# Interleaving the value projections with other TensorE work in a two-stack macaron kernel

## The chip, the cores and the metric

The kernel runs on one core of one Trainium2 chip. The metric is the device time of one execution in microseconds, as the median over runs; before the change it is 3822.61 us (three runs, 3816.11 to 3842.17). The engines are called as in the profile: PE is TensorE's matmul stream, PEld its weight loads, DVE is VectorE, ACT is ScalarE, POOL is GpSimd, SP is SyncE.

## The reference

The input x has 2048 tokens of 128 channels. Three residual blocks follow each other: a stack of six attention and feed-forward layers, a retention layer, and the same stack again with the same weights.

```python
x = x + 0.5 * ffn_ref(_layernorm(x), ...)        # six layers
x = x + attn_ref(_layernorm(x), ...)             # retention, 8 heads, group norm
x = x + 0.5 * ffn_ref(_layernorm(x), ...)        # six layers again

for i in range(DEPTH):                           # inside ffn_ref, DEPTH = 6
    x = attn_layer(shift_tokens(x), Wqkv[i], q_scale[i], k_scale[i], Wo[i]) + x
    x = ffn_layer(shift_tokens(x), ln_g[i], ln_b[i], W1[i], b1[i], W2[i], b2[i]) + x
```

attn_layer projects to 16 heads of 64 channels, divides q and k by their norms, rotates them with position tables, and attends within windows of 32 tokens and the window before. ffn_layer is a layer norm, a gated GELU of width 341 and a projection back.

## The kernel before, in words

Everything is fp32. A tile is 128 tokens, so a layer has 16 tiles and a stack 96. The stack runs as a software pipeline of slots: slot c starts tile c, and in the same slot works on tiles c-1 to c-5 in their later steps. For every fourth slot a group of 512 tokens (4 tiles) is in the feed-forward part, in the slots with c mod 4 = 0 (ffn_centre), 1 and 2 (ffn_up) and 3 (ffn_up, ffn_down and the residual). The function slot is written out once per engine, and in it the order of each engine's work is written by hand. The engines are kept in step by semaphores: each operation waits for the counts it needs and raises one when it is done. Slots 0 to 11 are written out, slots 12 to 91 are five iterations of a hardware loop over 16 slots (all_slots), and slots 92 to 103 are written out again. This holds for both stacks.

The steps that the change and the prediction touch, for one tile:

- project_qk(k), k = 0 to 3 (L809): a projection of the tile with quarter k of the q and k weights into bank k mod 2 of QA. It waits until rotate(k-2) on DVE has freed the bank. square(k) on ACT (L434), rotate(k) on DVE (L590, L595) and square_sum(k) (L603) follow.
- qk_transpose(lag, k) (L893): four 128x128 transposes of the normalised tile into TB, evacuated by qk_out (L448) to QT or KT. Number 3 comes two slots after its tile, and its evacuation is what scores wait for.
- scores (L907 for the mask, L916 for 64 small products), then maximum and subtraction on DVE (L664, L668), Exp on ACT (L495), and p_transpose (L852) with p_out (L460) on ACT.
- project_v(w), w = 0 to 3 (L869): the values of window w of a tile four slots back. Each is four products of 128 rows by 32 columns on four column tiles of the array (tile_position=(0, 32 * q)), all for 512 output columns, into bank w mod 2 of VS. In the profile one fp32 product is two matmuls, so one project_v is 8 matmuls. v_out(w) (L454) on ACT evacuates it; project_v(2) and (3) wait for v_out(0) and (1).
- attend (L828): column-tiled products of the probabilities with V for the tile five slots back; ACT copies the result to ON (L482), out_transpose (L836) turns it with one transpose, and the residual on DVE (L622) adds it to the stream.

The residual is the last step of a DVE slot, except for the feed-forward work of some slots, and waits for the out_transpose that PE issues in its next slot. At the end of a loop body DVE passes it before it branches back.

Around the value projections PE's order in a slot is: project_qk(0), attend, p_transpose(4, 1), project_v(0), project_v(1), out_transpose, project_qk(1), qk_transpose(1, 0), qk_transpose(1, 1), project_v(2), project_v(3), project_qk(2), project_qk(3), qk_transpose(2, 3), scores, qk_transpose(1, 2), p_transpose(3, 0), with the feed-forward steps between them.

Of the kernel before, what the change touches and what calls it, by code (L numbers as in the profile page):

```python
# [27 lines left out]
def by_tile(per, n, it, add=0):  # L28
    v = per * n + add
    return v if it is None else it * (TPL * per) + v  # L30
# [7 lines left out]
def by_layer(per, n, it, add=0):  # L38
    v = per * n + add
    return v if it is None else it * per + v  # L40
# [7 lines left out]
def after(engine, sem, per, m, k, it, s):  # L48

    if it is None and m >= (s + 1) * TILES:  # L50
        m, k = (s + 1) * TILES - 1, per - 1
    need(engine, sem, by_tile(per, m, it, k + 1))


def build_macaron(nc, x, w_qk, w_vt, w_out, q_rows, w1, w2, prm_ffn, w_ret, gn, tables, consts, mask_n, ident,
# [5 lines left out]
    with ctx:  # L61
# [123 lines left out]
        def live(c, lag, it):  # L185
            return it is not None or 0 <= c - lag < TILES
# [239 lines left out]
        def _(ac):  # L426
            def slot(c, it, s):
# [3 lines left out]
                def square(k):  # L431
                    ac.wait_ge(s_qk, by_tile(4, n, it, k + 1))
                    need(ac, s_red, by_tile(4, n, it, k - 1))
                    nc.scalar.activation(SQ[:, k % 2, :], QA[:, k % 2, :], ACT.Square).then_inc(s_sq, 1)  # L434

                def qk_out(lag, k):
                    m = n - lag
                    j = m % 4
                    if k < 3:
                        ac.wait_ge(s_tt, by_tile(3, m, it, k + 1))  # L440
                    else:
                        ac.wait_ge(s_tt3, by_tile(1, m, it, 1))
                    after(ac, s_st, 1, m - 2 if k % 2 == 0 else m - 3, 0, it, s)
                    lo = 4 * (k // 2)
                    src = TB[:, (0, 1, 1, 0)[k], :].rearrange("p (a n) -> p a n", n=P)
                    dst = QT[:, m % 2, lo:lo + 4, :] if k % 2 == 0 else \
                        KT[:, lo:lo + 4, WIN + j * P:WIN + (j + 1) * P]
                    nc.scalar.activation(dst, src, ACT.Copy).then_inc(s_te if k < 3 else s_te3, 1)  # L448

                def v_out(w):  # L450
                    m = n - 4
                    ac.wait_ge(s_vp, by_tile(4, m, it, w + 1))
                    after(ac, s_o, 1, m - 3, 0, it, s)
                    nc.scalar.activation(V4[:, m % 4, w, :], VS[:, w % 2, :], ACT.Copy).then_inc(s_ve, 1)  # L454
# [40 lines left out]
                    nc.scalar.activation(Z[:, m % 2, :], Z[:, m % 2, :], ACT.Exp, scale=8.0).then_inc(s_ex, 1)  # L495
                if live(c, 1, it):
                    qk_out(1, 0)
                    qk_out(1, 1)
                if live(c, 4, it):
                    v_out(2)  # L500
                if live(c, 0, it):
                    square(2)
                if live(c, 4, it):
# [290 lines left out]
        def _(pe):  # L794
            mm = nc.tensor.matmul

            def slot(c, it, s):
# [35 lines left out]
                def out_transpose():  # L833
                    m = n - 5
                    pe.wait_ge(s_oe, by_tile(1, m, it, 1))
                    nc.tensor.transpose(TB[:, 1, 0:P], ON[:, m % 2, :], IDF).then_inc(s_ot, 1)  # L836
# [19 lines left out]
                def project_v(w):  # L856
                    m = n - 4
                    j = m % TPL
                    if j == 0 and w == 0:
                        pe.wait_ge(s_mw, by_layer(16, m // TPL, it, 16))  # L860
                    if w < 2:
                        if edge:
                            after(pe, s_ve, 4, n - 5, 2 + w, it, s)
                        after(pe, s_z, 1, n - 3, 0, it, s)
                    else:
                        after(pe, s_ve, 4, m, w - 2, it, s)
                    a = j * P + w * WIN
                    for q in range(4):
                        last = mm(VS[32 * q:32 * q + 32, w % 2, :], Y[:, a:a + WIN], MW[:, q, :], start=True,  # L869
                                  stop=True, tile_position=(0, 32 * q), skip_group_check=True)  # L870
                    last.then_inc(s_vp, 1)

                def qk_transpose(lag, k):
                    m = n - lag
                    pe.wait_ge(s_qn, by_tile(4, m, it, k + 1))
                    if k == 0:
                        if edge:
                            after(pe, s_te, 3, n - 2, 0, it, s)
                            after(pe, s_te3, 1, n - 3, 0, it, s)
                        after(pe, s_pe, 2, n - 4, 1, it, s)  # L880
                    elif k == 1:
                        if edge:
                            after(pe, s_te, 3, n - 2, 2, it, s)
                        after(pe, s_res, 1, n - 5, 0, it, s)
                    elif k == 2:
                        pe.wait_ge(s_te, by_tile(3, m, it, 2))
                    else:
                        if edge:
                            after(pe, s_pe, 2, n - 4, 1, it, s)
                            after(pe, s_te3, 1, n - 3, 0, it, s)  # L890
                        after(pe, s_te, 3, n - 1, 0, it, s)
                    for b in range(4):
                        last = nc.tensor.transpose(TB[:, (0, 1, 1, 0)[k], b * P:(b + 1) * P],  # L893
                                                   QN[:, m % 2, k, b * P:(b + 1) * P], IDF)
                    last.then_inc(s_tt if k < 3 else s_tt3, 1)
# [49 lines left out]
                def ffn_down(m):  # L945
                    w = HCH[m][1]
                    if m == 0:
                        if up2_g % NG == 0:
                            pe.wait_ge(s_w2, by_layer(16, s * DEPTH + up2_g // NG, it, 16))
                        pe.wait_ge(s_h, by_group(3, s * GROUPS + up2_g, it, 3))  # L950
                    last = mm(FB[:, 1, :], W2[0:w, m, :], HB[0:w, m, :], start=(m == 0), stop=(m == 2))  # L951
                    if m == 2:
                        last.then_inc(s_dn, 1)
# [18 lines left out]
                if live(c, 4, it):  # L972
                    p_transpose(4, 1)
                    project_v(0)
                    project_v(1)
                if live(c, 5, it):
                    out_transpose()
                if live(c, 0, it):
                    project_qk(1)
                if live(c, 1, it):  # L980
                    qk_transpose(1, 0)
                    qk_transpose(1, 1)
                if live(c, 4, it):
                    project_v(2)
                    project_v(3)
                if live(c, 0, it):
                    project_qk(2)
                if up2_g is not None:
                    ffn_down(0)
                if live(c, 0, it):  # L990
                    project_qk(3)
                if up2_g is not None:
# [194 lines left out]
```

## Time and profile before

| what | value |
|---|---|
| median of three runs | 3822.61 us |
| the profiled execution, device time | 3842.17 us |
| its span, first to last instruction | 3840.4 us |
| mean granted clock of TensorE | 0.950 |
| PE busy | 3503.5 us (91%) |
| PE weight loads busy | 1890.2 us (49%) |
| DVE busy | 2839.2 us (74%) |
| ACT busy | 2381.7 us (62%) |
| POOL busy | 2295.0 us (60%) |

Busy time is the time in which an engine has an instruction running. Matmuls are pipelined, so each one's shown duration reaches into the next; what a block of matmuls costs is the distance from its first start to the first start of the next block. A granted clock of 1.0 is 2.4 GHz, 0.5 is 1.2 GHz. Most of the span is the two stacks, about 100 to 1812 us and 2100 to 3800 us; between them lies the retention layer, where PE is less busy.

### The profile page before, as it was taken

How to read it: one execution, taken by the hardware profiler on the slowest of the kernel's cores; microseconds unless marked ns; L12 is line 12 of the kernel's file. 1: busy time of each engine (PE TensorE's matmuls, PEld its weight loads, DVE VectorE, ACT ScalarE, POOL GpSimd, SP SyncE). 2: the span in 40 equal slices, each digit the busy share in tenths (PEclk: the TensorE clock that was granted, in tenths of full speed). 3: DMA queues.
4: the chain of work that ended last, by engine and by line, in shares of the span. 5: the costliest groups of instructions: out<-in, count | busy, mean ns of one | idle time of the engine just before them, and what ended most of it. 6: DMA issues, size and time to landing. Idle time of an engine off the chain costs nothing.

```text
span 3840.4 us, 129350 instructions
## 1 busy us (share of the span) xinstructions
PE 3503.5 (91%) x51660; PEld 1890.2 (49%) x51660; DVE 2839.2 (74%) x6058; ACT 2381.7 (62%) x4153; POOL 2295.0 (60%) x2171
## 2 busy tenths in 40 slices
PE   3799999999999999999676899999999999999997
PEld 2355555545545545554343455555545545545553
DVE  1788878878878878886324888878878878878883
ACT  1566766766766766766202567667667666666674
POOL 0676766667667667664001766766667666666661
PEclk6899999999999999999667999999999999999998
DMA  5000000000000000000000000001001001001000
GB/s 179 10 14 22 22 15 22 22 15 22 22 15 23 20 15 23 22 10 19 35 0 3 10 13 23 22 15 32 13 14 34 11 14 34 11 14 34 13 5 12
DMA packets 50171, 83.78 MB, mean 22 GB/s; under 512 B 7168, under 2 KB 37120, under 8 KB 47232
## 3 DMA queue, kind: packets, MB, share of 16 engines
q1 hardware_dynamic: 49536, 75.05, 6.2%
q8 instruction: 431, 7.06, 0.7%
q14 instruction: 204, 1.67, 0.1%
HBM read 67.69 MB, written 7.34 MB: 20 GB/s over the span
## 4 chain that ended last, share of the span: by engine, by line
PE 81%; issue 10%; DVE 4%; ACT 3%; DMA 1%; POOL 1%; SPq 0%; DVEq 0%; ACTq 0%; POOLq 0%
PE VS L869 18%; PE QA L809 17%; PE TB L828 10%; PE TB L893 9%; PE VS L916 7%; PE TB L852 5%; PE FB L942 3%; PE FB L943 3%; PE FB L951 3%; PE VS L907 2%; ACT KT L448 1%; PE TB L836 1%; PE FB L927 1%; PE FB L932 1%; DMA KT<-in_w_out 1%
## 5 line engine op out<-in xcount | busy, mean ns | idle before, releaser
L330 POOL TENSOR_TENSOR QN<-T 128x512 f32<-128x512 f32 x768 | 979.3, 1275 | 715.8 <-DVE T L595 715.8
L337 POOL TENSOR_TENSOR QN<-QN,RR 128x512 f32<-128x512 f32 x768 | 801.7, 1044 | 308.6 <-DVE RR L616 308.6
L809 PE MATMUL QA<-WQ,Y 128*128 128x512 f32 x1536 | 810.0, 625 | 66.9 <-DVE Y L681 26.1
L869 PE MATMUL VS<-MW,Y 128*32 128x512 f32 x6144 | 738.7, 598 | 2.8 <-DVE Z L668 2.8
L434 ACT ACTIVATE SQ<-QA 128x512 f32<-128x512 f32 x768 | 458.7, 597 | 285.8 <-PE QA L809 252.9
L595 DVE TENSOR_TENSOR T<-QA,TAB 128x256 f32<-128x256 f32 x1536 | 571.0, 412 | 4.4 <-issue 4.4
L590 DVE TENSOR_TENSOR T<-QA,TAB 128x512 f32<-128x512 f32 x768 | 522.9, 681 | 48.8 <-issue 21.6
L622 DVE TENSOR_TENSOR Y<-TB,Y 64x128 f32<-64x128 f32 x384 | 111.0, 289 | 568.2 <-PE TB L836 565.5
L454 ACT ACTIVATE V<-VS 128x512 f32<-128x512 f32 x768 | 461.1, 600 | 90.0 <-PE VS L869 89.4
L603 DVE TENSOR_REDUCE SSQ<-SQ 128x8 f32<-128x512 f32 x768 | 486.7, 675 | 0.0
L893 PEld LDWEIGHTS TB<-CST,QN 128*128 128x128 f32 x3072 | 358.4, 142 | 238.3 <-issue 189.6
L893 PE MATMUL TB<-CST,QN 128*128 128x128 f32 x3072 | 447.8, 278 | 15.1 <-POOL QN L337 14.4
L346 POOL TENSOR_TENSOR Z<-Z,RC 128x512 f32<-128x512 f32 x384 | 394.3, 1048 | 109.7 <-DVE RC L648 109.7
L809 PEld LDWEIGHTS QA<-WQ,Y 128*128 128x128 f32 x1536 | 265.2, 201 | 361.7 <-DVE T L595 214.5
L828 PEld LDWEIGHTS TB<-V,PT 128*32 128x32 f32 x12288 | 332.9, 112 | 157.0 <-issue 85.4
L448 ACT ACTIVATE QT<-TB 128x512 f32<-128x512 f32 x384 | 228.0, 594 | 282.7 <-PE TB L893 277.6
L828 PE MATMUL TB<-V,PT 128*32 128x128 f32 x12288 | 386.9, 279 | 3.7 <-ACT QT L448 3.5
L869 PEld LDWEIGHTS VS<-MW,Y 128*32 128x32 f32 x6144 | 160.4, 109 | 297.0 <-issue 294.0
L448 ACT ACTIVATE KT<-TB 128x512 f32<-128x512 f32 x384 | 231.9, 604 | 117.7 <-PE TB L893 117.7
L916 PEld LDWEIGHTS VS<-KT,QT 64*32 64x32 f32 x24576 | 255.2, 105 | 92.6 <-issue 92.2
L916 PE MATMUL VS<-KT,QT 64*32 64x64 f32 x24576 | 288.7, 226 | 8.8 <-issue 8.7
L664 DVE TENSOR_REDUCE MX<-VS 128x8 f32<-128x512 f32 x384 | 245.1, 678 | 33.9 <-PE VS L916 32.7
(154 smaller groups left out, 4316.7 us busy)
## 6 DMA issues: line engine op xcount, KB each, us to landing
TAB<-in_tables SPq DMA_DIRECT2D x192, 128.0 KB, 2.1
WQ<-in_w_qk SPq DMA_DIRECT2D x48, 256.0 KB, 3.2
MW<-m_dram SPq DMA_DIRECT2D x12, 1024.0 KB, 4.9
m_dram<-QN SPq DMA_DIRECT2D x6, 1024.0 KB, 4.9
W1R<-in_w SPq DMA_DIRECT2D x12, 341.0 KB, 3.4
KT<-in_w_vt SPq DMA_DIRECT2D x6, 512.0 KB, 5.8
KT<-in_w_out SPq DMA_DIRECT2D x6, 512.0 KB, 6.6
W<-in_w SPq DMA_DIRECT2D x12, 192.0 KB, 2.3
```

The source lines that it names most:

```text
L330: po.tensor_tensor(QN[:, n % 2, k, :], T1[:, k, :], T2[:, k, :], ALU.add).then_inc(s_add, 1)
L337: po.tensor_tensor(heads(QN[:, m % 2, k, :]), heads(QN[:, m % 2, k, :]), RR[:, m % 2, 8 * k:8 * k + 8].unsqueeze(2).to_broadcast([P, 8, DH ...
L448: nc.scalar.activation(dst, src, ACT.Copy).then_inc(s_te if k < 3 else s_te3, 1)
L454: nc.scalar.activation(V4[:, m % 4, w, :], VS[:, w % 2, :], ACT.Copy).then_inc(s_ve, 1)
L590: nc.vector.tensor_tensor(heads(T1[:, k, :]), heads(QA[:, b, :]), tab[:, 0:DHEAD].unsqueeze(1).to_broadcast([P, 8, DHEAD]), ALU.mult)
L595: ins = nc.vector.tensor_tensor(t2[:, :, half, :], q2[:, :, 1 - half, :], tab[:, DHEAD + 32 * half:DHEAD + 32 * half + 32].unsqueeze(1).to ...
L603: nc.vector.tensor_reduce(SSQ[:, n % 2, 8 * k:8 * k + 8], heads(SQ[:, k % 2, :]), AX.X, ALU.add)\
L809: mm(QA[:, k % 2, :], Y[:, j * P:(j + 1) * P], WQ[:, k, :], start=True, stop=True).then_inc(s_qk, 1)
L828: last = mm(TB[32 * w:32 * w + 32, 1, 0:P], PT[:, m % 2, b, 32 * w:32 * w + 32], v, start=(b == 0), stop=(b == CH - 1), tile_position=(0, ...
L869: last = mm(VS[32 * q:32 * q + 32, w % 2, :], Y[:, a:a + WIN], MW[:, q, :], start=True, stop=True, tile_position=(0, 32 * q), skip_group_c ...
L893: last = nc.tensor.transpose(TB[:, (0, 1, 1, 0)[k], b * P:(b + 1) * P], QN[:, m % 2, k, b * P:(b + 1) * P], IDF)
L916: last = mm(bank[32 * w:32 * w + 32, :, ch, :], QT[r, m % 2, ch, w * WIN:(w + 1) * WIN], KT[r, ch, a:a + 2 * WIN].rearrange("p (a k) -> p ...
```

## The change

The two pairs of value projections on PE are pulled apart. project_v(1) comes after out_transpose, qk_transpose(1, 1) after project_v(2), and project_v(3) after project_qk(2) and, in slots with c mod 4 = 3, after ffn_down(0). On ACT v_out(2) comes ahead of qk_out(1, 1). No operation is added or removed, and no wait is changed.

```diff
@@ -495,9 +495,10 @@
                 if live(c, 1, it):
                     qk_out(1, 0)
-                    qk_out(1, 1)
                 if live(c, 4, it):
                     v_out(2)
+                if live(c, 1, it):
+                    qk_out(1, 1)
                 if live(c, 0, it):
                     square(2)
@@ -972,21 +973,24 @@
                 if live(c, 4, it):
                     p_transpose(4, 1)
                     project_v(0)
-                    project_v(1)
                 if live(c, 5, it):
                     out_transpose()
+                if live(c, 4, it):
+                    project_v(1)
                 if live(c, 0, it):
                     project_qk(1)
                 if live(c, 1, it):
                     qk_transpose(1, 0)
-                    qk_transpose(1, 1)
                 if live(c, 4, it):
                     project_v(2)
-                    project_v(3)
+                if live(c, 1, it):
+                    qk_transpose(1, 1)
                 if live(c, 0, it):
                     project_qk(2)
                 if up2_g is not None:
                     ffn_down(0)
+                if live(c, 4, it):
+                    project_v(3)
                 if live(c, 0, it):
                     project_qk(3)
```

The line numbers of PE's functions grow by one and those of PE's slot by up to four. PE's row at the first pair, in a slot with c mod 4 = 1 inside the loop, before the change (L836 is out_transpose; one row L869 with x4 is one project_v; REGISTER_ALU rows compute what a wait compares with):

```order
L852 MATMUL TB<-CST,Z 128x128 x4
L869 MATMUL VS<-MW,Y 32x512 x8
L836 MATMUL TB<-CST,ON 128x128
L45 REGISTER_ALU
L809 MATMUL QA<-WQ,Y 128x512
```

The same place on PE after the change:

```order
L853 MATMUL TB<-CST,Z 128x128 x4
L870 MATMUL VS<-MW,Y 32x512 x4
L837 MATMUL TB<-CST,ON 128x128
L870 MATMUL VS<-MW,Y 32x512 x4
L45 REGISTER_ALU
L810 MATMUL QA<-WQ,Y 128x512
```

The transpose of the attention output now stands between the two halves. PE's row at the second pair, same slot, before (L893 with x8 is qk_transpose(1, 0) and (1, 1)):

```order
L893 MATMUL TB<-CST,QN 128x128 x8
L869 MATMUL VS<-MW,Y 32x512 x8
L45 REGISTER_ALU
L809 MATMUL QA<-WQ,Y 128x512
L45 REGISTER_ALU
L809 MATMUL QA<-WQ,Y 128x512
L45 REGISTER_ALU
L893 MATMUL TB<-CST,QN 128x128 x4
```

And after:

```order
L894 MATMUL TB<-CST,QN 128x128 x4
L870 MATMUL VS<-MW,Y 32x512 x4
L894 MATMUL TB<-CST,QN 128x128 x4
L45 REGISTER_ALU
L810 MATMUL QA<-WQ,Y 128x512
L870 MATMUL VS<-MW,Y 32x512 x4
L45 REGISTER_ALU
L810 MATMUL QA<-WQ,Y 128x512
L45 REGISTER_ALU
L894 MATMUL TB<-CST,QN 128x128 x4
```

One run of 8 column-tiled products became two of 4, with full-width work between and around them. ACT's row between Exp and the last evacuations, before (L448 is qk_out, L454 is v_out, L434 is square):

```order
L448 ACTIVATE QT<-TB 128x512
L440 REGISTER_ALU
L45 REGISTER_ALU
L448 ACTIVATE KT<-TB 128x4x128
L452 REGISTER_ALU
L454 ACTIVATE V<-VS 128x512
L432 REGISTER_ALU
L434 ACTIVATE SQ<-QA 128x512
L452 REGISTER_ALU
L454 ACTIVATE V<-VS 128x512
L432 REGISTER_ALU
L434 ACTIVATE SQ<-QA 128x512
```

And after:

```order
L448 ACTIVATE QT<-TB 128x512
L452 REGISTER_ALU
L454 ACTIVATE V<-VS 128x512
L440 REGISTER_ALU
L45 REGISTER_ALU
L448 ACTIVATE KT<-TB 128x4x128
L432 REGISTER_ALU
L434 ACTIVATE SQ<-QA 128x512
L452 REGISTER_ALU
L454 ACTIVATE V<-VS 128x512
L432 REGISTER_ALU
L434 ACTIVATE SQ<-QA 128x512
```

The first V evacuation of the two and the KT evacuation changed places; the rest stands as before.

## Rows read from the trace of the kernel before

**Rows 1.** The page, busy time, share of the span and instructions of each engine.
```profile
PE 3503.5 (91%) x51660; PEld 1890.2 (49%) x51660; DVE 2839.2 (74%) x6058; ACT 2381.7 (62%) x4153; POOL 2295.0 (60%) x2171
```

**Rows 2.** Windows, mid-stack: length, busy of PE, PEld, DVE, ACT, POOL; PEclk, DMA, GB/s.
```profile
600.00:900.00 300.00, 287.90 (x4502) 155.06 (x4504) 237.92 (x517) 203.80 (x356) 201.00 (x190) 0.98 0.07 19
```

**Rows 3.** Who waited for whom: us in total, times, longest.
```profile
DVE Y L622 <- PE TB L836: 565.5, 192, 9.0
...
PE VS L907 <- ACT KT L448: 73.4, 102, 1.0
...
PE QA L809 <- DVE T L595: 25.2, 18, 2.6
```

**Rows 4.** Timeline of PE, a slot with c mod 4 = 1: start, us, instructions.
```profile
946.82 0.66 PE L852 MATMUL TB<-CST,Z 128*128 128x128 f32 x4
947.41 1.92 PE L869 MATMUL VS<-MW,Y 128*32 128x512 f32 x16
949.26 0.33 PE L836 MATMUL TB<-CST,ON 128*128 128x128 f32 x1
949.43 1.02 PE L809 MATMUL QA<-WQ,Y 128*128 128x512 f32 x2
950.29 1.04 PE L893 MATMUL TB<-CST,QN 128*128 128x128 f32 x8
951.26 1.92 PE L869 MATMUL VS<-MW,Y 128*32 128x512 f32 x16
953.11 1.98 PE L809 MATMUL QA<-WQ,Y 128*128 128x512 f32 x4
954.93 0.60 PE L893 MATMUL TB<-CST,QN 128*128 128x128 f32 x4
```

**Rows 5.** Timeline of PE, other neighbours in the same group of slots.
```profile
942.20 0.65 PE L893 MATMUL TB<-CST,QN 128*128 128x128 f32 x4
942.69 0.60 PE L852 MATMUL TB<-CST,Z 128*128 128x128 f32 x4
943.13 1.02 PE L932 MATMUL FB<-SQF,CST 128*128 128x512 f32 x2
...
978.30 1.02 PE L943 MATMUL FB<-XN,W 128*85 128x512 f32 x2
979.25 1.96 PE L828 MATMUL TB<-V,PT 128*32 128x128 f32 x64
```

**Rows 6.** Timeline of PEld, the weight loads of the slot of rows 4.
```profile
947.86 0.13 PEld L869 LDWEIGHTS VS<-MW,Y 128*32 128x32 f32 x4 [0.30 <-issue]
948.29 0.13 PEld L869 LDWEIGHTS VS<-MW,Y 128*32 128x32 f32 x4 [0.30 <-issue]
949.26 0.14 PEld L836 LDWEIGHTS TB<-CST,ON 128*128 128x128 f32 x1 [0.84 <-issue]
```

**Rows 7.** Timeline of PE and DVE at loop back edges, and a window there.
```profile
1142.55 1.92 PE L869 MATMUL VS<-MW,Y 128*32 128x512 f32 x16
...
1150.71 3.64 PE L809 MATMUL QA<-WQ,Y 128*128 128x512 f32 x4 [2.39 <-DVE T L595]
1154.14 1.11 PE L927 MATMUL FB<-Y,CST 128*128 128x512 f32 x2
...
1144.77 0.59 DVE L622 TENSOR_TENSOR Y<-TB,Y 64x128 f32<-64x128 f32 x2 [7.25 <-PE TB L836]
1148.19 0.69 DVE L590 TENSOR_TENSOR T<-QA,TAB 128x512 f32<-128x512 f32 x1 [2.83 <-issue]
...
2565.05 2.38 PE L809 MATMUL QA<-WQ,Y 128*128 128x512 f32 x4 [1.26 <-DVE T L595]
...
1151.00:1154.20 3.20, 3.20 (x5) 1.08 (x5) 3.20 (x7) 1.08 (x2) 3.20 (x3) 0.50 0.02 5
```

**Rows 8.** Timeline of ACT, a slot with c mod 4 = 0: the square and the key evacuation.
```profile
938.41 0.60 ACT L434 ACTIVATE SQ<-QA 128x512 f32<-128x512 f32 x1
939.60 0.60 ACT L448 ACTIVATE KT<-TB 128x512 f32<-128x512 f32 x1 [0.58 <-PE TB L893]
```

## The prediction

> **What bounds the kernel now.** I read the page first, then who waited for whom on TensorE, then TensorE's instructions in order of time over one group of four slots, and last the few places where it stands still. On the page TensorE (PE) is busy 3503.5 of 3840.4 us [rows 1]. In a stretch in mid-stack it is busy 287.90 of 300 us at a granted clock of 0.98, while VectorE (DVE) has 237.92, ScalarE (ACT) 203.80 and GpSimd 201.00 [rows 2]. So TensorE is the bound of both stacks. The table of its waits holds only one large entry inside the slots: the mask matmul of scores (L907) waits for the last key evacuation, 73.4 us in 102 places, about 0.7 us each [rows 3]. That wait follows directly from its own transpose and stays wherever projections of V stand. The waits for rotations (L595, 25.2 us) lie almost wholly at the back edges of the hardware loop, 8 in all (five iterations in each of two stacks).
>
> In a normal slot TensorE therefore issues back to back, and the time of a slot is the sum of the distances from one block's start to the next. These distances repeat to 0.01 us from slot to slot. Readers should subtract starts in [rows 4] and [rows 5], not read the durations, which overlap.
>
> **What the rows say of mixing.** Projections of V (L869) use a quarter of the array's columns each, four at a time; all other work beside them here uses the full array. A full 128x512 fp32 matmul pair takes 0.86 (949.43 to 950.29, [rows 4]), but 0.95 if column-tiled work follows (978.30 to 979.25, [rows 5]): entering costs 0.09. In [rows 5] four transposes take 0.44 (942.69 to 943.13), so one takes 0.11, but 0.49 directly after tiled work (942.20 to 942.69): a transpose that leaves tiled work costs 0.05. In [rows 4] four transposes between two tiled blocks take 0.59 (946.82 to 947.41), which is 0.44 + 0.05 + 0.09, so the parts add up. The lone transpose of out_transpose behind tiled work takes 0.17 (949.26 to 949.43), 0.06 over 0.11. Four projection matmuls behind tiled work take 1.82 (953.11 to 954.93) and not 1.72: leaving into a 512-wide matmul costs 0.10. Sixteen tiled matmuls take 1.85 (947.41 to 949.26); their weight loads step by 0.43 per wave of four [rows 6], so 4 x 0.43 = 1.72 is work and 0.13 is paid once per block at its end. In [rows 6] the loads of the following transpose begin only at 949.26, where its matmul begins: nothing was preloaded across the switch.
>
> By the Trainium skill, page "TensorEngine Tiling (Array Packing)", Key Properties, changing the tiling mode drains TensorE; this rule speaks against the change, and the trace agrees, with 0.95 for 0.86. The page "TensorE: Matmul & The Clock Gate", Single matmul latency, puts the part of a matmul that isn't streaming at 166 ns on a warm clock; were each of the four added switches of a slot to cost that, an estimate from this page would be 0.66 us per slot, near the sum below but not used in it.
>
> **The change, part by part.** It adds no instruction and removes none. It splits both pairs of V projections: two tiled blocks of 16 become four of 8.
>
> First pair, with out_transpose now between the halves. Before: 1.85 + 0.17 + 0.86 = 2.88 (947.41 to 950.29, [rows 4]). After: 8 tiled matmuls at 2 x 0.43 + 0.13 = 0.99; the transpose, left and entered, 0.11 + 0.06 + 0.09 = 0.26; 0.99 again; and the projection, which now itself follows tiled work, 0.86 + 0.10 = 0.96. Sum 3.20, so +0.32 to +0.33. Slots with both: tiles 5 to 99, 95 per stack, 190 in all: 190 x 0.33 = 62.7 us.
>
> Second pair. Before: 0.97 + 1.85 + 1.82 = 4.64 (950.29 to 954.93). After: transposes 0.54, V 0.99, transposes 0.49, projection 0.86 + 0.09 = 0.95, V 0.99, projection 0.97: 4.93, so +0.29. In a slot with ffn_down the down matmul takes the entering cost instead and the sum is the same. 93 such slots per stack, 186 x 0.29 = 53.9 us. Together +116.6 us, 0.62 per slot.
>
> What is late or early through it: out_transpose comes 0.86 earlier, so the residual on VectorE does too, and rotate(0) starts about 0.5 earlier (it then waits for the square on ScalarE). VectorE waits 565.5 us for it over 192 slots, 2.9 a slot [rows 3], and TensorE doesn't wait for it, so this gives nothing in a normal slot. The transpose qk_transpose(1,1) comes about 1.3 later, after its residual and its normalised tile; its evacuation is only needed a slot later. project_v(3) moves behind project_qk(2), whose bank rotate(0) has freed well before. On ScalarE v_out(2) keeps step with TensorE. v_out(3) and square(3) move later and stand ahead of the key evacuation that scores wait for. Now ScalarE stands idle 0.58 before that evacuation [rows 8]. After, square(3) ends about 0.7 after its projection, while a full FFN matmul (0.86) and the transposes (0.44) lie between projection and evacuation: about 0.6 of cover left. If it is gone, scores start later by what is missing, which is the second rival.
>
> At the 8 back edges VectorE comes late: it does the residual of the slot before at 1144.77, after TensorE's out_transpose, and only then starts the next body, 2.83 us of issue later [rows 7]. TensorE waits 2.39 us for it in the first stack, 1.26 in the second. Here out_transpose 0.86 earlier brings rotate(0) and project_qk(2) forward by 0.86, and project_v(3) fills the wait for rotate(1). From 1142.55 to 1154.14 TensorE needs 11.59 us. After, at full clock, project_qk(2) starts 7.30 behind the first V block, and 0.95 + 0.99 + 0.97 lead to 10.2: 1.4 saved. But the clock is 0.50 from 1151.0 to 1154.2 [rows 7], and if that stretch stays, project_v(3) and project_qk(3) cost 1.9 more: 0.5 lost. In the second stack the same reckoning saves 0.2. I take -0.3 a boundary in place of +0.62: 8 x 0.92 = -7.4 us.
>
> Sum: +116.6 - 7.4 = +109 us. Against the profiled execution: span 3840.4 + 109 = 3949, with 1.8 us around it 3951 (+2.8%). That execution is the slowest of the three (3842.17); on their median, 3822.61, it is 3932 us. A measurement of this kernel can tell about 1% (38 us) from no change.
>
> Bounds of the sum: the switch costs are read from the same kinds of neighbours, except a tiled block of 8, which no row of before shows. If its end cost were shared as in a block of 16, half of the 0.13 would go at each of the two added blocks: -0.13 a slot, -25 us. If the whole 0.13 were absent there it is -49 us. On the other side, a wait of 0.1 per slot that I overlook is +19 us.
>
> **The rivals.** (A) The switches are hidden (not slower). If weight loads were pulled ahead across the switch and a block's end overlapped the next block, then the four added switches would cost nothing, and only the back edges would remain: 8 x about -1.2 (the 0.86 of the earlier residual, and V work that fills the wait) = -10 us, 3813 us. Against it stand 0.95 for 0.86 and 0.59 for 0.44 in every slot. It decides for "no measurable change" if the cost falls under 0.2 us a slot, a third of what the rows give. The Trainium skill, page "TensorE: Matmul & The Clock Gate", Step-by-step, has weight loads pulled ahead of running matmuls when they target the background weight buffer; by that rule the loads at a switch would be hidden too. The trace disagrees: 0.84 us of idle weight load stand before 949.26 [rows 6].
>
> (B) The new wait takes over: v_out(3) and square(3) delay the key evacuation in the two slots of four where only FFN centre or down matmuls cover it, by up to 0.6 us. 96 x 0.6 = +58 us on top: 3990 us. For it: ScalarE is already idle only 0.58 there. Against: the square isn't before the transposes' end by my reckoning.
>
> (C) VectorE paces the kernel, and its earlier start is a gain: 0.86 x 190 = 163 us less, 3660 us plus the switches, 3776. Against it: VectorE's 79% busy [rows 2], its 2.9 us of idle before each residual [rows 3], and that TensorE has no such waits inside the slots.
>
> (D) Partial sharing: added cost near 0.3 to 0.35 per slot, as in the bounds: about 3880 us.
>
> **How the numbers follow.** Forecast (0.5 to 0.75 us a slot) 0.83; A 0.04; B 0.06; C 0.02; D 0.05. The range runs from 3900, just above D's reach, to 3965, which holds drift of the runs and a small part of B. Slower by over 1% is the forecast, B, and D: 0.94, less 0.02 for noise: 0.92. Within 1%: A and that noise, 0.05. Faster: C and an unlooked-for gain, 0.03.
>
> **What would show it.** Right: L869 in blocks of 8 with 0.99 from start to next start; the lone transpose at 0.26 between them; four slots' time up by 2.5 us; TensorE's busy time up little, idle time inside slots unchanged in the table of waits apart from weight loads. The L907 waits stay at 0.69 in some 100 places. Wrong: a V block of 8 at 0.86 (A or D); L907 waits growing or their number rising (B); L595 waits in normal slots, or slots shorter than 16 us (C); at back edges a wait for rotate(1) that remains although project_v(3) stands ahead of it.

## The result, and the profile after

The changed kernel takes 3923.66 us as the median of five runs (3919.78 to 3933.7), beside 3823.3 us for five runs of the kernel before. The ratio is 1.0256, with a 95% interval of 1.023 to 1.0282: 2.6% slower, some 100 us. The profiled execution has a span of 3915.3 us.

The page of the kernel after, the busy row, answers to [rows 1]; the window of mid-stack answers to [rows 2].

```profile
PE 3590.0 (92%) x51660; PEld 1831.4 (47%) x51660; DVE 2866.5 (73%) x6058; ACT 2413.5 (62%) x4153; POOL 2295.5 (59%) x2171
```

```profile
600.00:900.00 300.00, 287.75 (x4299) 145.33 (x4288) 232.01 (x499) 198.20 (x342) 193.69 (x183) 0.98 0.06 19
```

TensorE is as busy as before in the window, but starts 4299 matmuls in it instead of 4502. The other engines do proportionally less. The same work takes TensorE longer.

Where, the timeline of PE of the kernel after shows, in a slot with c mod 4 = 0 (columns as in [rows 4]):

```profile
725.37 0.66 PE L853 MATMUL TB<-CST,Z 128*128 128x128 f32 x4
725.96 1.06 PE L870 MATMUL VS<-MW,Y 128*32 128x512 f32 x8
726.96 0.33 PE L837 MATMUL TB<-CST,ON 128*128 128x128 f32 x1
727.21 1.07 PE L870 MATMUL VS<-MW,Y 128*32 128x512 f32 x8
728.21 1.12 PE L810 MATMUL QA<-WQ,Y 128*128 128x512 f32 x2
729.17 0.60 PE L894 MATMUL TB<-CST,QN 128*128 128x128 f32 x4
729.70 1.06 PE L870 MATMUL VS<-MW,Y 128*32 128x512 f32 x8
730.70 0.66 PE L894 MATMUL TB<-CST,QN 128*128 128x128 f32 x4
731.19 1.02 PE L810 MATMUL QA<-WQ,Y 128*128 128x512 f32 x2
732.15 1.07 PE L870 MATMUL VS<-MW,Y 128*32 128x512 f32 x8
733.14 1.13 PE L810 MATMUL QA<-WQ,Y 128*128 128x512 f32 x2
734.10 1.02 PE L928 MATMUL FB<-Y,CST 128*128 128x512 f32 x2
```

Subtract the starts. A V block of 8 takes 1.00 (725.96 to 726.96), the lone transpose between two blocks 0.25 (it was 0.17), the first pair with its neighbours 3.21 (725.96 to 729.17; 2.88 in [rows 4]), the second 4.93 (729.17 to 734.10; 4.64 in [rows 4]). The weight loads of the kernel after, in the timeline of PEld, show that nothing is preloaded across a switch:

```profile
690.19 0.14 PEld L837 LDWEIGHTS TB<-CST,ON 128*128 128x128 f32 x1 [0.84 <-issue]
690.45 0.16 PEld L870 LDWEIGHTS VS<-MW,Y 128*32 128x32 f32 x8
691.45 0.30 PEld L810 LDWEIGHTS QA<-WQ,Y 128*128 128x128 f32 x2 [0.84 <-issue]
```

At both exits from V work the loads stand idle for 0.84 us and start only with their own matmul, as at 949.26 in [rows 6]. Before, this happened at two exits from V in a slot; now at four.

The table of waits of the kernel after (us in total, times, longest) answers to [rows 3]:

```profile
DVE Y L623 <- PE TB L837: 478.6, 192, 8.5
...
PE VS L908 <- ACT KT L448: 72.7, 102, 0.9
...
PE QA L810 <- DVE T L596: 20.2, 17, 1.9
```

No new wait of TensorE's matmuls stands in it. Weight loads of V now wait for ScalarE's evacuations (106.8 us in 144 places, 2.2 us in 6 before), but the distances above show no cost of it. The one before scores is as it was, and the timeline of ACT of the kernel after shows that square(3), now later, still leaves 0.70 us of idle ahead of the key evacuation (0.58 in [rows 8]):

```profile
734.30 0.60 ACT L434 ACTIVATE SQ<-QA 128x512 f32<-128x512 f32 x1 [0.43 <-PE QA L810]
735.60 0.60 ACT L448 ACTIVATE KT<-TB 128x512 f32<-128x512 f32 x1 [0.70 <-PE TB L894]
```

At a back edge of the loop, the timelines of PE and DVE of the kernel after, and a window there, answer to [rows 7]:

```profile
1164.98 2.07 PE L810 MATMUL QA<-WQ,Y 128*128 128x512 f32 x2 [3.86 <-DVE Y L682]
1166.98 3.64 PE L829 MATMUL TB<-V,PT 128*32 128x128 f32 x64
1171.15 1.07 PE L870 MATMUL VS<-MW,Y 128*32 128x512 f32 x8
...
1178.39 1.13 PE L810 MATMUL QA<-WQ,Y 128*128 128x512 f32 x2 [1.84 <-DVE T L596]
...
1181.40 1.02 PE L928 MATMUL FB<-Y,CST 128*128 128x512 f32 x2
...
1172.51 0.59 DVE L623 TENSOR_TENSOR Y<-TB,Y 64x128 f32<-64x128 f32 x2 [7.92 <-PE TB L837]
...
1179.50:1182.50 3.00, 3.00 (x16) 1.16 (x16) 2.88 (x7) 1.68 (x3) 2.58 (x4) 1.00 0.00 0
```

The residual follows the first V block by 1.36 us (1171.15 to 1172.51) where it took 2.22 (1142.55 to 1144.77). From the first V block to the centre matmul are 10.25 us, 11.59 before. The granted clock behind the wait is 1.00 here; it was 0.50 there.

The edge is longer than this stretch, though. Ahead of it TensorE stands idle before project_qk(0), and then works at a lower clock for a while. The same place in the kernel before:

```profile
1137.58 2.07 PE L809 MATMUL QA<-WQ,Y 128*128 128x512 f32 x2 [3.53 <-DVE Y L681]
1139.58 2.45 PE L828 MATMUL TB<-V,PT 128*32 128x128 f32 x64
```

attend and the transposes behind it took 2.97 there (1139.58 to 1142.55) and take 4.17 here (1166.98 to 1171.15). From project_qk(0) to the centre matmul are 16.42 us after and 16.56 before, so at this one edge hardly anything is gained: the half clock behind the wait is gone, and there is more of it in front (a granted clock of 0.82 over those 2.97 us, 0.56 over the 4.17). What the edges give is therefore taken over all eight, further down.

The two profiled spans lie only 74.9 us apart, though the medians lie 100 apart. Most of the difference is in the retention layer between the stacks, which the change doesn't touch. A window over it, first of the kernel before, then of the kernel after:

```profile
1825.00:2150.00 325.00, 226.95 (x934) 125.12 (x940) 136.70 (x237) 74.78 (x137) 45.65 (x44) 0.70 0.04 12
```

```profile
1874.00:2182.00 308.00, 211.04 (x910) 114.93 (x908) 135.29 (x234) 74.07 (x136) 44.13 (x42) 0.75 0.04 13
```

That stretch was granted less clock in the profiled execution of before and took some 16 us longer. So times are compared as ratios of medians below, and slots by their own distances.

### The profile page after: what moved, and what is told of

Same layout as the page of the kernel before. It is cut to its first block, busy times and chain, and to the rows that moved or that the text cites. A ratio compares the mean times of both kernels' runs of the same rounds, so it can differ in the third digit from the quotient of the medians.

```text
span 3915.3 us, 129350 instructions
## 1 busy us (share of the span) xinstructions
PE 3590.0 (92%) x51660; PEld 1831.4 (47%) x51660; DVE 2866.5 (73%) x6058; ACT 2413.5 (62%) x4153; POOL 2295.5 (59%) x2171
## 4 chain that ended last, share of the span: by engine, by line
PE 83%; issue 10%; ACT 3%; DVE 2%; POOL 1%; DMA 1%; SPq 0%; DVEq 0%; ACTq 0%; POOLq 0%
PE VS L870 19%; PE QA L810 18%; PE TB L829 9%; PE TB L894 9%; PE VS L917 7%; PE TB L853 5%; PE FB L943 3%; PE FB L952 3%; PE FB L944 3%; PE VS L908 2%; ACT KT L448 2%; PE TB L837 1%; PE FB L928 1%; PE FB L933 1%; DMA KT<-in_w_out 1%
## 5 line engine op out<-in xcount | busy, mean ns | idle before, releaser
L810 PE MATMUL QA<-WQ,Y 128*128 128x512 f32 x1536 | 845.5, 634 | 59.3 <-DVE T L596 20.2
L870 PE MATMUL VS<-MW,Y 128*32 128x512 f32 x6144 | 816.3, 605 | 1.7 <-DVE Z L669 1.7
L454 ACT ACTIVATE V<-VS 128x512 f32<-128x512 f32 x768 | 458.5, 598 | 233.4 <-PE VS L870 232.5
L434 ACT ACTIVATE SQ<-QA 128x512 f32<-128x512 f32 x768 | 459.9, 599 | 198.9 <-PE QA L810 172.9
L894 PE MATMUL TB<-CST,QN 128*128 128x128 f32 x3072 | 488.6, 282 | 15.4 <-POOL QN L337 15.4
L810 PEld LDWEIGHTS QA<-WQ,Y 128*128 128x128 f32 x1536 | 240.2, 194 | 415.8 <-issue 365.6
L448 ACT ACTIVATE QT<-TB 128x512 f32<-128x512 f32 x384 | 227.5, 593 | 291.6 <-PE TB L894 291.5
L448 ACT ACTIVATE KT<-TB 128x512 f32<-128x512 f32 x384 | 230.9, 601 | 122.1 <-PE TB L894 122.1
L460 ACT ACTIVATE PT<-TB 128x512 f32<-128x512 f32 x384 | 228.3, 595 | 55.4 <-PE TB L853 55.2
```

Of the source, the lines that this page charges most:

```text
L810: mm(QA[:, k % 2, :], Y[:, j * P:(j + 1) * P], WQ[:, k, :], start=True, stop=True).then_inc(s_qk, 1)
```

## The experiments

The last column is the time of four normal slots in the middle of a stack: in each profile, the distances between the first matmuls of successive attends, the median of each of the four kinds of slot in the second stack, summed (for the kernel after the four that stand around the rows above; in the first stack gaps inside scores lengthen some of the medians). Ratios are against runs of before on the same chip.

| kernel | median us | ratio, 95% interval | four slots, us |
|---|---|---|---|
| before | 3823 | 1 | 68.19 |
| after | 3923.66 | 1.0256 (1.023 to 1.0282) | 70.68 |
| first pair split | 3874.92 | 1.0141 (1.0119 to 1.0163) | 69.53 |
| second pair split | 3885.76 | 1.0171 (1.0147 to 1.0195) | 69.57 |
| ScalarE's order alone | 3832.24 | 1.0001 (0.9984 to 1.0019) | 68.19 |
| after, project_v(3) earlier | 3920.7 | 1.0224 (1.0197 to 1.0251) | 70.67 |
| after, out_transpose tiled | 3893.48 | 1.0187 (1.0169 to 1.0206) | 69.97 |
| V next to attend | 3769.98 | 0.9859 (0.9841 to 0.9877) | 67.03 |
| same, left into a transpose | 3775.6 | 0.9852 (0.9823 to 0.9881) | see text |
| out_transpose first | 3820.49 | 0.9968 (0.9953 to 0.9983) | 68.59 |
| residual later | 4012.9 | 1.0485 (1.0467 to 1.0502) | 72.65 |
| V next to attend, residual later | 3877.58 | 1.0136 (1.0119 to 1.0153) | 69.76 |
| one V block, residual later | 3820.03 | 0.9976 (0.9966 to 0.9986) | 68.41 |
| V next to attend, room for the residual | 3756.51 | 0.9817 (0.9804 to 0.983) | 66.87 |

The theory was that each entry into and exit from column-tiled work costs a fixed time on TensorE, so that the number of V blocks decides. The rivals were a wait brought about by the later V evacuations, and the order of the work as such.

### The two halves of the change

First pair split alone, on the kernel before:

```diff
                     project_v(0)
-                    project_v(1)
                 if live(c, 5, it):
                     out_transpose()
+                if live(c, 4, it):
+                    project_v(1)
```

> The kernel before with only the first pair split: out_transpose between project_v(0) and project_v(1). Theory (each added entry into and exit out of column-tiled work costs what the neighbours showed): +0.33 us in each of 190 slots, +63 us, less about 1 us at each of 8 back edges because the residual on VectorE comes 0.86 us earlier: +53 us over before, 3876 us. Transpose between two V blocks at 0.26 us, V blocks of 8 at 0.99 us. Rival 1 (the cost comes from moving project_v(3) and v_out(3) late, not from switches): within 10 us of before. Rival 2 (cost is in the first pair alone): +100 us.

Measured 3874.92 us. Four slots cost 1.34 us more, 0.335 each, and the forecast of 3876 held.

Second pair split alone, on the kernel after:

```diff
                     project_v(0)
+                    project_v(1)
                 if live(c, 5, it):
                     out_transpose()
-                if live(c, 4, it):
-                    project_v(1)
```

> The changed kernel with the first pair put back together; only the second pair is split, with v_out(2) ahead of qk_out(1,1). Theory: +0.29 us in 186 slots, +54 us, nothing at the back edges: 3877 us, so that first and second pair add up to the whole. Rival 1 (late v_out(3) and square(3) make scores wait): the L907 waits grow over 0.69 us and the kernel is near 3920 us. Rival 2 (the switches are free, all the cost is in out_transpose's place): within 10 us of before.

Measured 3885.76 us, 65 over before where 54 was expected. Both halves together add 120 us, the whole change 100, so the halves don't simply add up. In the slots they come to 0.68 us and the whole change to 0.62, which is about 11 us over 190 slots. In half of the slots a cost stands here that the whole change doesn't have: slots with c mod 4 = 2 and 3 cost 0.40 more than before, not 0.29. Timelines of this kernel, DVE, PEld and PE, in a slot with c mod 4 = 3:

```profile
706.89 0.74 DVE L596 TENSOR_TENSOR T<-QA,TAB 128x256 f32<-128x256 f32 x2
...
707.68 0.30 PEld L810 LDWEIGHTS QA<-WQ,Y 128*128 128x128 f32 x2
...
707.69 1.12 PE L810 MATMUL QA<-WQ,Y 128*128 128x512 f32 x2
708.65 1.02 PE L952 MATMUL FB<-HB,W 128*128 128x512 f32 x2
```

rotate(0) ends at about 707.6. project_qk(2) waits for it, and its weight load can only start at 707.68, with its matmul, so that the pair takes 0.96 and not 0.86. In the kernel after, where the residual and with it rotate(0) come earlier, the same load starts 0.11 ahead of its matmul at 712.88, and the pair takes 0.86:

```profile
712.77 0.30 PEld L810 LDWEIGHTS QA<-WQ,Y 128*128 128x128 f32 x2
```

The matmul stream doesn't appear as waiting at 707.69, yet 0.10 us is gone: what only uncovers the weight load shows as a distance.

The back edges go the other way. Taken over the two slots around each edge, as further down, they give about 17 us with the first pair alone, 3 with the second and 15 with the whole change. Of the 20 us between the halves and the whole some 14 so have no place; the interval of each of the three ratios is 8 to 10 us either way.

ScalarE's part alone, on the kernel before:

```diff
                     qk_out(1, 0)
-                    qk_out(1, 1)
                 if live(c, 4, it):
                     v_out(2)
+                if live(c, 1, it):
+                    qk_out(1, 1)
```

> The kernel before with only ScalarE's part of the change: v_out(2) ahead of qk_out(1,1), TensorE's order as before. Theory: nothing on ScalarE is late enough for TensorE to wait, so no difference, within 5 us of before (3820). Rival (ScalarE's order carries part of the cost or gives something back at the back edges): more than 8 us either way.

Ratio 1.0001, and the four slots don't differ by 0.01 us. ScalarE's order carries nothing.

### Number of blocks against place, and the tiling itself

Still four V blocks, project_v(3) at another place, on the kernel after:

```diff
                     qk_transpose(1, 1)
+                if live(c, 4, it):
+                    project_v(3)
                 if live(c, 0, it):
                     project_qk(2)
                 if up2_g is not None:
                     ffn_down(0)
-                if live(c, 4, it):
-                    project_v(3)
```

> The changed kernel with project_v(3) ahead of project_qk(2): still four V blocks, at another place. Theory (it counts how many switches there are, not where): the distances of the second pair add up to the same 4.93 us, slots as in the changed kernel, back edges within 1 us each: 3921 us, within 8 us. Rival (project_v(3) behind project_qk(2) is what costs, through the bank or through square(3)): 3880 us.

Measured 3920.7 us, and 70.67 us for four slots beside 70.68. The place of that block doesn't matter.

The same order as after, but out_transpose in the tiling of its neighbours. The result is the same transpose, by four products with the identity:

```diff
-                    nc.tensor.transpose(TB[:, 1, 0:P], ON[:, m % 2, :], IDF).then_inc(s_ot, 1)
+                    for q in range(4):
+                        last = mm(TB[32 * q:32 * q + 32, 1, 0:P], ON[:, m % 2, 32 * q:32 * q + 32], IDF, start=True,
+                                  stop=True, tile_position=(0, 32 * q), skip_group_check=True)
+                    last.then_inc(s_ot, 1)
```

> The changed kernel, same order, with out_transpose written as four column-tiled products with the identity (8 matmuls of 128 columns instead of one), so that it is in the same tiling as the V blocks on both sides. It does more work: 0.21 us instead of 0.11. Theory of switches: the entry 0.09, the exit 0.06 and one block end 0.13 go, 0.10 of work comes: -0.17 us in 190 slots, -33 us, 3891 us. Rival (the cost is one of order and dependences, or of more and shorter runs, not of the array's tiling): +0.10 us a slot, +20 us, 3943 us.

Measured 3893.48 us, 30 below the kernel after with eight matmuls in place of one. Its timeline of PE at the first pair:

```profile
703.15 1.07 PE L873 MATMUL VS<-MW,Y 128*32 128x512 f32 x8
704.03 0.40 PE L838 MATMUL TB<-CST,ON 128*32 128x128 f32 x8
704.25 1.04 PE L873 MATMUL VS<-MW,Y 128*32 128x512 f32 x8
705.22 1.12 PE L810 MATMUL QA<-WQ,Y 128*128 128x512 f32 x2
```

The V block before it takes 0.88 and not 1.00, and the transposing work 0.22 and not 0.25 though it is eight matmuls. Order and dependences are as in the kernel after. What differs is the tiling, and that one transposing matmul has become eight ordinary ones. This points to the change of tiling as the cause. Switches with no transposing at them cost time too, so it isn't the transposing alone: a full 512-wide pair ahead of tiled work takes 0.95 and not 0.86 [rows 5], and one behind V takes 0.10 more in the kernel before. The next experiment puts tiled work beside tiled work without it.

The other way round, one tiled block fewer than before. attend is tiled like V, so V may follow it directly:

```diff
 # TensorE
-                    p_transpose(4, 1)
                     project_v(0)
                     project_v(1)
+                    p_transpose(4, 1)
 # ScalarE
-                    p_out(4, 1)
                     v_out(0)
                 if live(c, 0, it):
                     square(0)
                 if live(c, 4, it):
+                    p_out(4, 1)
                     v_out(1)
```

> The kernel before with project_v(0) and project_v(1) moved directly behind attend, which is column-tiled in the same way, and p_transpose(4,1) behind them (ScalarE: p_out(4,1) behind square(0)). This takes one tiled block away from every slot instead of adding two. Theory of switches: exit 0.05, entry 0.09 and one block end 0.13 go, -0.28 us in 190 slots: -53 us, 3770 us, faster than before by 1.4%. Rival (TensorE's order costs only through waits, and there are none here): no change, 3823 us. Rival (the probabilities' evacuation or the maximum on VectorE comes late): a wait before project_v(0) or qk_transpose(1,0), slower than before.

Measured 3769.98 us against a forecast of 3770: 1.4% faster than before. In its timeline of PE attend now takes 1.77 to the next start (702.90 to 704.67) and not 1.89, and the transposes behind V 0.49 and not 0.59:

```profile
702.90 1.95 PE L828 MATMUL TB<-V,PT 128*32 128x128 f32 x64
704.67 1.90 PE L869 MATMUL VS<-MW,Y 128*32 128x512 f32 x16
706.50 0.66 PE L852 MATMUL TB<-CST,Z 128*128 128x128 f32 x4
706.99 0.27 PE L836 MATMUL TB<-CST,ON 128*128 128x128 f32 x1
707.10 1.02 PE L809 MATMUL QA<-WQ,Y 128*128 128x512 f32 x2
```

A refinement leaves the second V block into a transpose. The edit is shown against the version with V next to attend; on ScalarE v_out(2) also comes ahead of qk_out(1, 1):

```diff
                     qk_transpose(1, 0)
-                    qk_transpose(1, 1)
                 if live(c, 4, it):
                     project_v(2)
                     project_v(3)
+                if live(c, 1, it):
+                    qk_transpose(1, 1)
```

> The version with V next to attend, and besides qk_transpose(1,1) moved behind project_v(3), so that the second V block is left into a transpose (0.05) and not into a projection (0.10); v_out(2) ahead of qk_out(1,1). Theory: -0.05 us in 186 slots, -9 us against the version with V next to attend: 3761 us. Rival (leaving costs the same into anything, or the later transpose makes a wait): 3770 us or more.

Measured 3775.6 us, a ratio of 0.9852 beside 0.9859, whose intervals cover each other: inconclusive as a time. In the slots the effect is there: three of the four kinds are 0.04 us shorter (17.36, 17.37 and 16.50 for 17.40, 17.41 and 16.54). The fourth kind is uneven between the stacks (15.64 and 15.89). This profile has 17.6 us of issue gaps inside scores, that of V next to attend 7.7; what sets them wasn't found.

### What VectorE's earlier residual is worth

out_transpose ahead of both V projections, on the kernel before:

```diff
                     p_transpose(4, 1)
+                if live(c, 5, it):
+                    out_transpose()
+                if live(c, 4, it):
                     project_v(0)
                     project_v(1)
-                if live(c, 5, it):
-                    out_transpose()
```

> The kernel before with out_transpose moved ahead of project_v(0), which stays together with project_v(1): VectorE's residual comes 2.0 us earlier than before and no switch is added. Theory: normal slots change by -0.02 us (the transpose leaves from full-width work, the projection behind V pays 0.10), or up to +0.1 where the copy of the attention output isn't ready in time; the gain is at the 8 back edges, where TensorE waits for rotate(0) less: 1 to 2 us each. Together -8 to -16 us, 3808 us. Rival (VectorE's earlier start is worth something in every slot): -100 us or more. Rival (the wait for the copy stands in every slot): +20 us or more.

Measured 3820.49 us, ratio 0.9968: 12 us faster, in the forecast band, but made up otherwise. The slots cost 0.10 each more, where I had reckoned -0.02: the sum left out the 0.05 by which p_transpose leaves attend, and the transpose waits a little for its copy. That is some 19 us lost. The two slots around each edge, less their 0.20 for the slots, are 2.7 us shorter in the first stack and 1.7 in the second, about 18 us over eight edges where 8 to 16 were expected. Slots and edges so cancel, and most of the 12 us isn't placed. Rival C, a gain in every slot, has no support.

If the residual is what holds VectorE at the back edge, it may be moved past it, on the kernel before:

```diff
+ # VectorE, behind rotate(0); attn_residual takes m = n - 5
+                if live(c, 5, it):
+                    ve.wait_ge(s_ot, by_tile(1, n - 5, it, 1))
+                    attn_residual(*HALVES[0])
+                    attn_residual(*HALVES[1]).then_inc(s_res, 1)
...
-                if live(c, 4, it):
-                    ve.wait_ge(s_ot, by_tile(1, n - 4, it, 1))
-                    attn_residual(*HALVES[0])
-                    attn_residual(*HALVES[1]).then_inc(s_res, 1)
```

> The kernel before with VectorE's residual of the attention moved from the end of a slot to behind rotate(0) of the next, so that VectorE doesn't wait for out_transpose before it branches back; TensorE's order as before. Theory (the other share of what the change did is that VectorE passes the back edge earlier): normal slots unchanged, TensorE's waits for rotations at the 8 back edges (2.4 and 1.3 us, and the one for rotate(1) behind it) go, 3.5 us in the first stack and 1.6 in the second: -20 us, 3803 us. Rival (the waits at back edges come from TensorE's own restart and stay): no change.

A clear miss: 4012.9 us, 4.9% slower. The table of waits of this kernel and its timeline of PE name the cause:

```profile
PE TB L894 <- DVE Y L622: 167.0, 184, 1.1
```

```profile
708.59 0.60 PE L894 MATMUL TB<-CST,QN 128*128 128x128 f32 x4
710.12 0.63 PE L894 MATMUL TB<-CST,QN 128*128 128x128 f32 x4 [0.93 <-DVE Y L622]
```

qk_transpose(1, 1) writes the bank that the residual reads, and now it waits 0.93 us in nearly every slot. By distances the slots are 1.11 us longer; the difference wasn't placed. The same with V next to attend:

> Both: V projections 0 and 1 directly behind attend, and the residual behind rotate(0). Theory (the two are independent): -53 - 20 = -73 us, 3750 us. Rival (with the switches gone VectorE or ScalarE is late): 3770 us or more.

3877.58 us, missed for the same reason: the wait is 0.5 us there (86.1 us in 182 places), and the slots are 0.68 longer than with V next to attend alone. And with all four V projections in one block behind attend, ScalarE's evacuations v_out(0) to (3) in the same order around square(0), ahead of p_out(4, 1):

```diff
                 if live(c, 4, it):
-                    p_transpose(4, 1)
                     project_v(0)
                     project_v(1)
+                    project_v(2)
+                    project_v(3)
+                    p_transpose(4, 1)
...
-                if live(c, 4, it):
-                    project_v(2)
-                    project_v(3)
```

> As the one before, and all four V projections in one block behind attend, so that one column-tiled block is left in a slot besides scores. Theory of switches: entry 0.11, block end 0.13 and exit 0.10 go once more, -0.32 us in 190 slots, -60 us: 3690 us, if nothing waits. But project_v(2) and (3) now follow so soon that they may wait 0.1 to 0.2 us each for v_out(0) and v_out(1), which would leave about 3720 us. Rival (ScalarE's evacuations can't keep up): waits of TensorE for V L454 of over 0.3 us a slot, and no gain over the one before, 3750 us.

3820.03 us where 3690 to 3720 was expected. Beside the run before it the step is 57.6 us, 0.34 in each slot. That is close to the 60 that the switches were to give, but by chance. The table of waits of this kernel has no line for the residual on the transposes any more, which alone should have given back 0.68 a slot. Another wait has come instead, for a rotation:

```profile
PE QA L807 <- DVE T L592: 58.9, 149, 1.5
```

Its timelines of PE and DVE, in a slot with c mod 4 = 0:

```profile
717.14 1.02 PE L807 MATMUL QA<-WQ,Y 128*128 128x512 f32 x2
...
718.87 1.02 PE L807 MATMUL QA<-WQ,Y 128*128 128x512 f32 x2
720.24 1.12 PE L807 MATMUL QA<-WQ,Y 128*128 128x512 f32 x2 [0.34 <-DVE T L592]
721.20 1.02 PE L925 MATMUL FB<-Y,CST 128*128 128x512 f32 x2
...
718.83 0.69 DVE L587 TENSOR_TENSOR T<-QA,TAB 128x512 f32<-128x512 f32 x1 [0.81 <-ACT SQ L434]
```

project_qk(3) needs the bank that rotate(1) reads. rotate(1) doesn't wait for the residual but for square(1) on ScalarE, which follows project_qk(1). With the second V block gone from between them, project_qk(1) and project_qk(3) are too close for that chain. From project_qk(2) to (3) are 1.37 and not 0.86, and project_qk(3) takes 0.96: 0.6 us in each of the slots with c mod 4 = 0, 1 and 2. In the slots with c mod 4 = 3, where ffn_down(0) stands between, that wait is absent, and the slot is 17.14 us beside 17.41 with V next to attend. There the saved switches show, 0.27 of the 0.32 forecast. The loads of V also wait for v_out (281.6 us in 384 places), and the matmuls hardly. In two of the other kinds of slot attend also takes up to 2.12 to the next start and not 1.77. So the forecast missed through a chain that it didn't have, project_qk(1), square(1), rotate(1), project_qk(3), and not through the evacuations of V, as its rival had it. This is read from the timelines; no run of its own tests it.

The last kernel puts the pieces together: V next to attend, the residual behind rotate(0), and qk_transpose(1, 1) behind project_v(3), so that it comes 1.85 us later and the residual has room.

> The version with V next to attend and qk_transpose(1,1) behind project_v(3), with the residual behind rotate(0). In the two versions before with that residual, TensorE waited 0.9 and 0.5 us in every slot before qk_transpose(1,1), which needs the residual to have read its bank. Theory (that wait is all that was wrong with the residual's new place): here the transpose stands 1.85 us later, so the wait is gone, and the waits for rotations at the back edges go too: 20 us below the same kernel with the residual at its old place, 3755 us, and no line for Y L622 among TensorE's waits. Rival (the back edges don't depend on the residual): 3775 us. Rival (rotate(1), now behind the residual, makes project_qk(3) wait): waits for T L595 in most slots, over 3800 us.

3756.51 us, 1.8% faster than before and forecast to 2 us. TensorE's table of waits in this kernel has no line in which a transpose waits for the residual. The waits for rotations are down from 25.2 us in 18 places to 11.0 in 10, all of them at the starts of the stacks and none at a back edge:

```profile
PE VS L909 <- ACT KT L448: 73.4, 102, 1.0
...
PE QA L811 <- DVE T L596: 11.0, 10, 1.5
```

## Why the prediction came out as it did

The forecast was 3932 us on the median of the kernel before, +109 us, in a range of 3900 to 3965; measured were 3923.66 and +100.

**The bound.** TensorE back to back inside the slots: right. The window is as full after as before, and no wait of its matmuls joined.

**The price of a switch.** Taken from distances of before: V blocks 0.99 forecast and 1.00 measured, the lone transpose 0.26 and 0.25, first pair +0.33 and +0.33, second +0.29 and +0.29, four slots +2.5 and 2.49. The one price without a row, the block of 8, lay where its neighbours put it. The drain that the Trainium skill names in "TensorEngine Tiling (Array Packing)", Key Properties, agrees with the runs: with the same tiling on both sides a V block took 0.88, where its two waves are 0.86. Its rule that weight loads are pulled ahead ("TensorE: Matmul & The Clock Gate", Step-by-step) isn't seen across a switch here: 0.84 us of idle loads stand at each exit from V.

**The back edges.** This term was mis-sized by about a factor of two. I took -0.92 us a boundary against the switches alone, -7.4 in all. Measured over the two slots around each edge, the mean goes from 44.62 to 44.22 us in the first stack and from 42.77 to 41.84 in the second, while four switches in each of the two slots add 1.24: -1.6 and -2.2 a boundary, about -15 in all. 116.6 - 15 is 101, and 100 was measured.

Two steps were off. One was to weigh in a half-clock stretch behind the wait. Before, it was there at all four edges of the first stack (a granted clock of 0.53 to 0.76 over the 3 us behind the wait), after at none. So the stretch from the first V block to the centre matmul went from 11.32 to 10.19 us there, the 10.2 reckoned at full clock; in the second stack it stayed at 9.10, where 0.2 was to be saved. The other is that the prediction had no term for what stands ahead of the V block. There TensorE is idle 3.2 to 3.9 us before project_qk(0) in the second stack of before, and 2.8 to 3.3 after. Whether the change did that isn't shown: with ScalarE's order alone, which leaves every normal slot as it was, the two slots around an edge are 45.19 and 41.80. Some of the 15 us may so be no effect of the change, and that the sum comes within 1 us of the measurement is in part luck.

One reading was wrong as well. The waits for rotations don't lie almost wholly at the back edges: 14.0 of the 25.2 us do, in 8 places, and 11.2 in 10 places at the starts of the stacks. The sum didn't use the total.

**The covers.** That ScalarE keeps step held, with 0.70 us to spare, and its order alone changed nothing. That rotate(0) has freed the bank of project_qk(2) "well before" was true of the whole change only. Without the first pair's earlier residual the bank came free so late that 0.10 us of a weight load lay open in half of the slots. The two parts of the change support each other by some 10 us, which a sum of parts doesn't show.

**The rivals.** A, switches that cost nothing, fell with each half and with the tiled transpose. B, scores waiting, fell with the unchanged 102 places. C, a gain by VectorE, fell in slots and held at the back edges alone. D, half the price, fell with 1.00 for a block of 8.

## What to carry to other kernels

On a TensorE that runs back to back, order by tiling: put products of one tiling next to each other and count the blocks, as each V block here cost about 0.3 us, whether it had 8 or 16 matmuls. Look first at what the blocks cover: with all of V in one block, project_qk(3) came too soon behind project_qk(1), and that cost 0.6 us in three slots of four, more than the switches gave. Price a reordering by start-to-start distances of neighbours in the profile, not by durations or waits. Before moving a step on another engine, look up who waits for the bank it reads: a step that seemed to sit in idle time of VectorE held TensorE for 0.93 us in 184 places.

## What the runs showed of the hardware that was not expected

- A wait that ends just as the matmul may start costs 0.10 us through its uncovered weight load and shows in no wait of the matmul (707.68 and 707.69 above).
- Between two V blocks eight small tiled matmuls are cheaper than one full-array transpose: 0.22 us in place of 0.25, and 0.88 in place of 1.00 for the V block ahead.
- TensorE has gaps of 0.2 to 2.1 us by issue inside scores, in 12 places before, in 4 after and in 19 in the version left into a transpose. They are enough to hide an effect of 8 us between two kernels. Their cause stays open.
